# Rank lookup of an edge sort: first positions as a 16-bit quotient and remainder, one matmul a column

## The edit

The first positions are stored as two fp16 numbers, position / 128 in rows 0 to 24 of `places` and position minus 128 times that (as it came out rounded in fp16) in rows 32 to 56, by a second small operation on VectorE, `low`, per step; `delta` is stored so once. The one-hot of the source block is made twice side by side, 2 x 32 wide, and transposed in one go; ScalarE scales its first 32 rows by 128 (`weight`) on the way to SBUF. The matmul then has 64 rows of fp16 in place of 25 rows of float32 and adds both parts up in PSUM.

```diff
--- before.py
+++ after.py
@@ -87,6 +87,7 @@
     STEPS = 18
     READ = RT + 1
     FR = 12
+    LOW = 32
     with ExitStack() as ctx:
         def sb(name, shape, dt):
             return ctx.enter_context(nc.sbuf_tensor(name, shape, dt))
@@ -373,12 +374,13 @@
 
 
         rec = sb("rec", [EP, RSLOTS, RT, RW], F32)
-        ohb = sb("ohb", [EP, 2, RT, NB], BF16)
+        ohb = sb("ohb", [EP, 2, RT, 2, LOW], BF16)
         ohc = sb("ohc", [EP, 2, RT, NB], F32)
         keyp = sb("keyp", [EP, 2, RT], F16)
-        ohbT = sb("ohbT", [NB, 2, RT, P], F32)
+        ohbT = sb("ohbT", [2 * LOW, 2, RT, P], F16)
+        weight = sb("weight", [2 * LOW, 1], F32)
         same = sb("same", [EP, RT, EP], F32)
-        places = sb("places", [NB, 2, RT, 2, NB], F32)
+        places = sb("places", [2 * LOW, 2, RT, 2, NB], F16)
         part = sb("part", [EP, RT, 2, NB], F32)
         inside = sb("inside", [EP, RT], F32)
         outside = sb("outside", [EP, RT, 2], F32)
@@ -412,7 +414,8 @@
         s_gated = sem("s_gated")
         s_delta = sem("s_delta")
         s_run = sem("s_run")
-        turned = [ps(f"turned{b}", [NB, RT, P], BF16) for b in range(2)]
+        s_low = sem("s_low")
+        turned = [ps(f"turned{b}", [2 * LOW, RT, P], BF16) for b in range(2)]
         keys = ps("keys", [EP, 2, 512])
         start = ps("start", [EP, RT, 2, NB])
         zp = [ps(f"zp{k}", [H, RT * EP // 2]) for k in range(2)]
@@ -445,6 +448,10 @@
             def _(pool):
                 nc.gpsimd.memset(rec[:], 0.0).then_inc(s_zero, 1)
                 nc.gpsimd.memset(hidden[:], 1.0).then_inc(s_zero, 1)
+                nc.gpsimd.memset(places[:], 0.0).then_inc(s_zero, 1)
+                nc.gpsimd.memset(weight[:], 1.0).then_inc(s_zero, 1)
+                pool.wait_ge(s_zero, 4)
+                nc.gpsimd.memset(weight[0:LOW], float(P)).then_inc(s_zero, 1)
                 with pool.Fori(0, RSTEPS // RSLOTS) as i:
                     for b in range(RSLOTS):
                         pool.wait_ge(s_ea[b], 16 * i + 16)
@@ -463,14 +470,15 @@
             def _(act):
                 def evacuate(n, slot, first):
                     act.wait_ge(s_turned, n + 1)
-                    nc.scalar.copy(ohbT[:, slot % 2, :, 0:EP], turned[slot % 2][:, :, 0:EP]).then_inc(s_evac, 1)
+                    nc.scalar.activation(ohbT[:, slot % 2, :, 0:EP], turned[slot % 2][:, :, 0:EP], ACT.Copy,
+                                         scale=weight[:, 0:1]).then_inc(s_evac, 1)
 
                 def copy_run(n, slot, first):
 
                     if past(n, 2):
                         act.wait_ge(s_rank, n - 1)
-                    nc.scalar.copy(places[:, slot % 2, :, 0], run[:, :, bass.ds(n * RT, RT)].rearrange("s d t -> s t d")
-                                   ).then_inc(s_run, 1)
+                    nc.scalar.mul(places[0:NB, slot % 2, :, 0], run[:, :, bass.ds(n * RT, RT)].rearrange("s d t -> s t d"),
+                                  1.0 / P).then_inc(s_run, 1)
 
                 def silu(n, slot, first):
                     half = RT * EP // 2
@@ -480,7 +488,7 @@
                                              bias=f1b[:, 0:1]).then_inc(s_silu, 1)
 
                 act.wait_ge(s_w, 64)
-                act.wait_ge(s_zero, 2)
+                act.wait_ge(s_zero, 5)
                 in_turns(act, [(copy_run, 0), (evacuate, 0), (silu, 0)], RSLOTS, RSTEPS)
 
             @block.tensor
@@ -489,8 +497,10 @@
 
                     b = slot % 2
                     pe.wait_ge(s_hot, n * 2 + 2)
+                    pe.sem_inc(s_tick, 1)
                     for j in range(RT):
-                        nc.tensor.transpose(turned[b][:, j, 0:EP], ohb[:, b, j], mem["ident_bf"][0:EP, 0:EP])
+                        nc.tensor.transpose(turned[b][:, j, 0:EP], ohb[:, b, j].rearrange("p k d -> p (k d)"),
+                                            mem["ident_bf"][0:EP, 0:EP])
                     if past(n, 1):
                         pe.wait_ge(s_dve2, n * STEPS - (STEPS - READ))
                     for j in range(RT):
@@ -510,6 +520,7 @@
 
                 def starts(n, slot, first):
                     pe.wait_ge(s_evac, n + 1)
+                    pe.wait_ge(s_low, n + 1)
                     pe.sem_inc(s_tick, 1)
                     for j in range(RT):
                         last = nc.tensor.matmul(start[:, j].rearrange("p k d -> p (k d)"), ohbT[:, slot % 2, j, 0:EP],
@@ -528,16 +539,20 @@
                     last.then_inc(s_gate, 1)
 
                 pe.wait_ge(s_w, 64)
-                pe.wait_ge(s_delta, 2)
+                pe.wait_ge(s_delta, 4)
                 in_turns(pe, [(lists, 0), (filters, 0), (starts, 0), (gates, 0)], RSLOTS, RSTEPS)
 
             @block.vector
             def _(dve):
                 v = nc.vector
+                dve.wait_ge(s_zero, 5)
+                deltas = delta[:].unsqueeze(1).to_broadcast([NB, RT, NB])
                 for k in range(2):
-                    v.tensor_copy(places[:, k, :, 1], delta[:].unsqueeze(1).to_broadcast([NB, RT, NB])
-                                  ).then_inc(s_delta, 1)
-                dve.wait_ge(s_zero, 1)
+                    v.tensor_scalar(places[0:NB, k, :, 1], deltas, 1.0 / P, None, ALU.mult).then_inc(s_delta, 1)
+                dve.wait_ge(s_delta, 2)
+                for k in range(2):
+                    v.scalar_tensor_tensor(places[LOW:LOW + NB, k, :, 1], places[0:NB, k, :, 1], -float(P), deltas,
+                                           ALU.mult, ALU.add).then_inc(s_delta, 1)
 
                 def hots(n, slot, first):
 
@@ -547,7 +562,8 @@
                     v.tensor_tensor(ohc[:, b], dblk[:, cols].unsqueeze(2).to_broadcast([EP, RT, NB]), iota,
                                     ALU.is_equal)
                     v.tensor_copy(keyp[:, b], key[:, cols]).then_inc(s_hot, 1)
-                    v.tensor_tensor(ohb[:, b], sblk[:, cols].unsqueeze(2).to_broadcast([EP, RT, NB]), iota,
+                    v.tensor_tensor(ohb[:, b], sblk[:, cols].unsqueeze(2).unsqueeze(3).to_broadcast([EP, RT, 2, LOW]),
+                                    mem["iota"][0:EP, 0:LOW].unsqueeze(1).unsqueeze(1).to_broadcast([EP, RT, 2, LOW]),
                                     ALU.is_equal).then_inc(s_hot, 1)
 
                 def ranks(n, slot, first):
@@ -581,6 +597,13 @@
                     dve.sem_inc(s_place, 1)
                     assert ch.n == STEPS, ch.n
 
+                def low(n, slot, first):
+
+                    dve.wait_ge(s_run, n + 1)
+                    v.scalar_tensor_tensor(places[LOW:LOW + NB, slot % 2, :, 0], places[0:NB, slot % 2, :, 0], -float(P),
+                                           run[:, :, bass.ds(n * RT, RT)].rearrange("s d t -> s t d"),
+                                           ALU.mult, ALU.add).then_inc(s_low, 1)
+
                 def weigh(n, slot, first):
 
                     dve.wait_ge(s_gate, n + 1)
@@ -588,7 +611,7 @@
                                     meta[:, bass.ds(n * RT, RT), 0:1].to_broadcast([EP, RT, H]), ALU.mult
                                     ).then_inc(s_gated, 1)
 
-                in_turns(dve, [(hots, 0), (ranks, 1), (weigh, 1)], RSLOTS, RSTEPS)
+                in_turns(dve, [(hots, 0), (ranks, 1), (low, 0), (weigh, 1)], RSLOTS, RSTEPS)
 
                 ch = Chain(dve, s_dve2, RSTEPS * STEPS)
                 place2 = mem["place2"][:]
```

## The computation

```python
edge_index = jnp.stack([src, dst])
batch0 = jnp.zeros((3125,), jnp.int32)
x = _layernorm(x + _L0_gnn_ref(x, edge_index, edge_attr_40, edge_weight, ...), axis=-1)
x = _layernorm(x + _L1_gnn_ref(x, edge_index), axis=-1)
x = _layernorm(x + _L2_gnn_ref(x, edge_weight, src, dst), axis=-1)
x = _layernorm(x + _L3_gnn_ref(x, edge_weight1, ..., src, dst, edge_type_8), axis=-1)
# inside _L0_gnn_ref, for every edge:
gate = jax.nn.silu(edge_attr @ F1W + F1b) @ F2W + F2b
```

## Where the time went without the edit

| | |
|---|---|
| Time, median of 3 runs | 10305.17 us (10300.12 to 10312.06) |
| Profiled execution | 10305.41 us, span 10303.6 us |
| Busy over the span | PE 73%, PEld 59%, DVE 58%, ACT 36%, POOL 46% |
| The changed loop in the span | first matmul at 265.3 us, last scatter issued at about 1534 us |

### One profiled run, no edit

One profiled execution on the slowest core, in us unless ns is written; L12 is line 12 of the kernel. 1 busy time (PEld: TensorE's weight loads), 2 busy tenths in 40 slices (PEclk: granted clock), 3 DMA queues, 4 the chain that ended last, 5 costly groups with the idle time before them and its releaser, 6 DMA issues. The chain is left out here.

```text
span 10303.6 us, 320385 instructions
## 1 busy us (share of the span) xinstructions
PE 7532.6 (73%) x107650; PEld 6085.0 (59%) x107651; DVE 5955.4 (58%) x19882; ACT 3749.0 (36%) x13000; POOL 4698.3 (46%) x6243
## 2 busy tenths in 40 slices
PE   2999995676657849976994997699588789832332
PEld 1777764555547749966993896699334344433332
DVE  6444448888866778987997899699510000011111
ACT  3222215777753326753772675477200000100000
POOL 0677770000006635532551553255365677256665
PEclk9999998888879979987996998799699899755555
DMA  8222224555429949955992996599488999311112
GB/s 322 58 59 60 59 54 146 181 181 185 142 85 306 310 144 256 264 164 152 262 263 61 257 262 172 148 263 264 135 320 324 343 366 365 129 34 18 18 18 18
DMA packets 1832085, 1846.79 MB, mean 179 GB/s; under 512 B 1450037, under 2 KB 1467989, under 8 KB 1786741
## 3 DMA queue, kind: packets, MB, share of 16 engines
q1 hardware_dynamic: 1717890, 1668.62, 52.6%
q0 software_dynamic: 112016, 153.10, 5.9%
q10 hardware_dynamic: 2016, 22.94, 0.6%
HBM read 1481.79 MB, written 360.62 MB: 179 GB/s over the span
## 5 line engine op out<-in xcount | busy, mean ns | idle before, releaser
L1616 POOL TENSOR_TENSOR s_rest<-s_msg 128x196 f32<-128x196 f32 x1488 | 764.9, 514 | 1906.5 <-ACT s_msg L1598 1810.0
L1208 PE MATMUL s_gotd<-m_table_d,s_hot 128*128 x17856 | 1363.4, 205 | 204.1 <-DMA s_hot<-OHT 195.0
L1598 ACT ACTIVATE s_msg<-s_gotd,s_es 128x49 f32<-128x49 f32 x5952 | 1310.4, 304 | 48.4
L1208 PE MATMUL s_gotq<-m_table_s,s_hot 128*128 x17856 | 1279.9, 185 | 8.5 <-issue 8.5
L1208 PEld LDWEIGHTS s_gotd<-m_table_d,s_hot 128*128 128x128 bf16 x17856 | 989.4, 96 | 293.9 <-DMA s_hot<-OHT 196.2
L1878 POOL DMA_INDIRECT REC<-m_sums x800 | 957.0, 1196 | 354.1 <-issue 346.2
L456 POOL DMA_INDIRECT REC<-rec,place x800 | 943.3, 1179 | 329.3 <-issue 214.9
L2141 POOL DMA_INDIRECT l_row<-H,l_rec x816 | 789.6, 968 | 614.4 <-DMA l_rec<-REC 335.0
L1649 DVE TENSOR_REDUCE s_tops<-s_mt 128x512 f32 (+1 forms) x1488 | 1013.7, 681 | 4.5 <-PE s_mt L1559 4.3
L1911 PE MATMUL p_acc<-p_row,p_feats 128*64 128x512 f32 (+1 forms) x4032 | 898.6, 569 | 158.4 <-DMA p_row<-ADJ 156.0
L1208 PEld LDWEIGHTS s_gotq<-m_table_s,s_hot 128*128 128x128 bf16 x17856 | 992.3, 97 | 5.4 <-issue 5.3
(11 more groups left out here) (418 smaller groups left out, 18945.9 us busy)
## 6 DMA issues: line engine op xcount, KB each, us to landing
s_hot<-OHT SPq DMA_DIRECT2D x1488, 384.0 KB
p_row<-ADJ SPq DMA_DIRECT2D x288, 1600.0 KB
s_rec<-REC SPq DMA_DIRECT2D x1488, 98.0 KB
OHT<-a_turned SPq DMA_DIRECT2D x372, 384.0 KB
g_hot<-OHT SPq DMA_DIRECT2D x372, 384.0 KB
ADJ<-a_acc POOLq DMA_DIRECT2D x25, 3200.0 KB
REC<-fill SPq DMA_DIRECT2D x124, 624.0 KB, 10.3
g_rec<-REC SPq DMA_DIRECT2D x372, 108.0 KB
```

Of the source, the lines that this page charges most:

```text
L1208: last = nc.tensor.matmul(out, hot, table[k][:, bass.ds(at, w)], start=(k == 0), stop=(k == 2))
L1598: last = nc.scalar.activation(msg[:, b % KEPT, j], gotd[b % KEPT][:, j, SW:2 * SW], ACT.Copy, scale=es[:, b % 2, j:j + 1])
L1616: nc.gpsimd.tensor_tensor(rest[:, b % KEPT].rearrange("p g w -> p (g w)"), msg[:, b % KEPT].rearrange("p g w -> p (g w)"), upper(msg[:, b ...
```

## Measured

New time over old: 0.996, so close to no change.

The changed kernel takes 10265.21 us (median of 6, 10251.39 to 10266.28) against 10303.51 us (median of 6): a ratio of 0.996, with a 95% interval of 0.995 to 0.997, or 38 us less. The span of its first profiled execution is 10249.6 us.

A forecast was written before the change was run, and what follows sets the result against it. TensorE paced the loop at 12.53 us a step, with GpSimd close behind and setting the pace after the change. A gap of about 0.5 us ahead of the first scatter gives 48 us less: 10,260 us, range 10,230 to 10,285.

The forecast's parts named there:

- TensorE set the pace before: Sorting loop before the change: TensorE busy for all 400 us of a stretch, so it sets the 12.53 us step.
- The change takes about 2.5 us of TensorE work out of a step: Sorting loop: `start` matmuls of 3.57 us a step become eight 16-bit ones, so TensorE falls to 10.0 us a step.
- Most of that is lost to GpSimd: Sorting loop: GpSimd's scatters then set the pace; a step becomes 12.2 to 11.85 us, saving 34 to 68 us.
- The gap ahead of the first scatter would be about 0.5 us: GpSimd, each loop step: gap falls from 0.98 us to about 0.5 us, between bounds 0.30 and 0.64 us; 48 us less.
- the lower bound that was forecast for the step: Sorting loop: shortest step forecast, 11.85 us, a saving of 68 us over 100 steps.
- 48 us forecast for the loop: Sorting loop, 100 steps: saving forecast from a gap of about 0.5 us ahead of each step's first scatter.
- VectorE keeps its slack: VectorE in the loop: wider one-hot and `low` add about 0.9 us a step; busy 190 of 400 us, it keeps slack.
- The lower clock for a TensorE that is no longer busy throughout: Rival, loop: TensorE's 10.0 us step becomes up to 20 us; for a tenth of steps, near 10,340 us; slower: 0.04.

## Afterwards

### Why the prediction was right

**TensorE set the pace before: it held.** With half of the scatters left out of the kernel before, the time stayed the same (ratio 0.9995, interval 0.9986 to 1.0005), a step remained 12.5 us, and TensorE was busy for 800 of 800 us.

**The change takes about 2.5 us of TensorE work out of a step: it held, a little short.** The float32 lookup of 3.57 us a step became eight fp16 matmuls of 1.05 us in all. With half of the scatters left out of the changed kernel, a step fell to 9.9 us (10.0 us was forecast), with TensorE busy for 400 of 400 us. This is 2.6 us less than before, worth 269 us in the time. The forecast took its price for the new matmuls from eight transposes (1.02 us a step), which it said have as wide a weight load. They do not, as the kernel before's rows from 600 to 1,400 us show:

```profile
L497 PE MATMUL keys<-m_ident_hf,keyp 125*125 125x125 f16 x512 | 71.4, 320 | 0.0
...
L493 PEld LDWEIGHTS turned<-m_ident_bf,ohb 125*25 125x25 bf16 x512 | 48.0, 135 | 5.8
```

The transposes load 25 columns of weights in 135 ns; the new lookup loads 125 columns in 221 ns but then moves only 50 columns where they move 125. The group `keys`, with 125 columns of both, takes 71.4 / 64 = 1.12 us a step. The three lie so close together that the wrong neighbour did no harm.

**Most of that is lost to GpSimd: this is the main cause of the outcome.** GpSimd issues eight indirect scatters a step. Each took 1.18 us before with 0.30 us to the next, and before the change only 0.98 us a step of its time, the gap ahead of the first, could hold a wait. In the changed kernel every gap is 0.30 us, and a step is 12.03 us, while TensorE is idle for 2.1 us of it. Where it is idle does not matter: in one profile it waits for edge attributes, in another for a copy by ScalarE, with the scatters nearly equally close together. Taking another 1.6 us a step out of TensorE's work there, by computing only half of the gates, changed next to nothing: 533 scatters in 800 us against 532. The same relief given to the kernel before, without the change, made it 41 us faster, about as much as the change's 38 us. Leaving out half of the scatters in the changed kernel took it to 275 us under the kernel before. So whatever lightened TensorE in this loop shortened it by 41 us (half the gates) to 54 us (the change and half the gates together), of the 68 us that there are at most until the scatters cost less: eight of 1.18 us and eight gaps of 0.30 us make some 11.85 us a step.

**The gap ahead of the first scatter would be about 0.5 us: wrong in size, and made up for by another miss.** The forecast lay between 0.30 us, seen between scatters, and 0.64 us, seen ahead of one first scatter; but that one, too, still ended a wait for VectorE. The gap fell to 0.30 us: waits that are already met add nothing that shows. Alone this would have given a step of about 11.85 us, the lower bound that was forecast for the step, and 68 us. But the scatters, taken at 1178 ns, came to 1202 ns in one profile of the changed kernel and 1195 ns in another, which gives back 8 x 24 = 192 ns or 8 x 17 = 136 ns a step. The sum, 48 us forecast for the loop, was met by 1251.6 - 1202.8 = 49 us in the first profile and 45 us in the second. That the sum fits so well is luck: two terms erred in opposite directions.

**VectorE keeps its slack: it held as busy time, and missed as contention.** The widened one-hot took 685 ns in place of 358 ns and the new small operation `low` 487 ns, together 0.8 us more a step where 0.9 us was forecast; with half of the scatters left out of the changed kernel TensorE was busy throughout beside them, so neither held it up. What was not seen is that VectorE's work lengthens scatters which begin within it. In the kernel before, GpSimd waited for VectorE ahead of each step; none of 512 scatters began within a compare, and none took over 1.19 us. Once GpSimd runs free, its scatters begin at any moment of VectorE's step. In the changed kernel 87 of 532 began within `low` or within a one-hot compare (`ohc` of the destination block, `ohb` of the source block), and these carry all of the some 12 us that the scatters grew by in 800 us; one that began 0.43 us ahead of the end of `low` took 1.49 us. Computing half of the gates in the kernel before, which has no `low` and the narrower `ohb`, gave scatters of 1188 ns too, so the old compares are enough for 10 of the 24 ns. How much falls on `low` differs by profile: 5.3 us of 12 in one, 1.2 us of 8.2 in the other. The Trainium skill, on its page "SBUF — State Buffer", section "SBUF: two separate sides", says that VectorE and GpSimd share a pair of ports under an exclusive lock, taken by a VectorE operation "in a 2-port perf mode, or with two SBUF inputs (only against a GpSimd op that reads SBUF)". The traces agree as to the second kind: `ohc`, `ohb` and `low`, within which the 87 long scatters began, have two inputs from SBUF, and the 122 scatters that began within an operation with one input from PSUM were not lengthened. Two small copies were suspected first, and rewriting them left the scatters at 1191 ns against 1195 ns. No run took `low` or the compares away, so this cause of the lengthening is read from the traces and not isolated.

**The lower clock for a TensorE that is no longer busy throughout did not come.** In the stretch from 600 to 1,000 us it was busy for 329 of 400 us, and its granted clock was 1.00, as before.

**The total moved by less than the loop.** The stage behind the loop began 51 and 47 us earlier in the two profiles of the changed kernel, while the medians differ by 38 and 37 us. From the start of that stage to the end the changed kernel took 8713.5 and 8729.7 us and the kernel before 8716.8 us. These are single executions, of code that is the same. Over eight profiles, three with the loop of the kernel before and five with the changed one, some of these with work left out or put differently, that stretch took 8713.5 to 8747.0 us, with no split by which loop ran first; so the spread is larger than the missing 10 us, and whether these belong to the change stays open.

### What to carry to other kernels

When one engine is busy for the whole of a loop, add up the next one's step as well, its fixed gaps between instructions included: here that sum was within 0.7 us of the limit, and a relief of 2.6 us earned 0.5 us. Take the floor from the gaps that are seen between instructions that wait for nothing (0.30 us), not from the one that ends a wait. And when the second engine becomes the limit it loses its place in step with the others, so that durations measured while it waited in step can be too low.

### What the runs showed of the hardware

Four waits that are already met, and in every fourth step a loop boundary, cost GpSimd nothing visible: from 600 to 1,400 us every gap ahead of a scatter was 0.30 to 0.31 us in the changed kernel's first profile.

A scatter of 125 rows that nothing lengthens takes 1178 to 1181 ns on GpSimd with eight or with four of them in a step, at a DMA share of 0.26 or 0.19, so the load on the DMA engines does not show in it. It is lengthened when it begins within a VectorE operation with two inputs from SBUF that still has over 0.12 us to run, by up to 0.33 us in the changed kernel's first profile and 0.47 us in its second, and not within one such as `same`, which reads PSUM.

VectorE's small operations are lengthened as well, and which of them depends on how the two engines lie to each other. In the changed kernel's first profile the six-column copy into the record took 349 ns instead of 179 ns, and the last of the three integer operations on eight elements 361 ns instead of 177 ns; in its second they took 283 and 230 ns. In the kernel before it was the conversion of the positions to integers, 425 ns against 166 ns with half of the scatters left out. None of it set the pace.
